# Input rows loaded in parts of 112 and 4, 96 and 6 partitions, and a new order of ScalarE's work in the first stage

### What does this kernel compute?

```python
# token stage: windows of 9 rows
key = x_win @ W_key;  qry = x_ctr @ W_qry
score = tanh(qry[:, :, None, :] + key + b) @ v      # (8, 742, 9)
h = sum over the window of x_win * softmax(score)   # (8, 742, 64)
# attention with sigmoid, on the layernorm of h
h = h + sigmoid((n @ q_weight) @ n.T) @ n           # n = layernorm(h)
# mixture of 16 experts, the two best of each row
h = h + sum over e of dispatch[e] * ((silu(n2 @ w1[e]) * (n2 @ w2[e])) @ w3[e])
```

### What was edited?

Each load of 116 partitions becomes one of 112 and one of 4, each of 102 becomes one of 96 and one of 6, so a pair has six loads and not three. ScalarE takes the second pair's `x_t` copy from VectorE. ScalarE's order becomes, for each pair from the second: copy `x_t`, a tanh third of the first pair, then the projection's results. The waits follow from this.

```diff
+XA, XB = 112, 96
@@ SyncE
             for b in range(2):
                 xb = x[2 * p + b]
-                rows = bass.AP(xb.tensor, xb.offset, [[C, KW], [TW * C, NT - 1], [1, C]])
-                sp.dma_start(xk[:, p, 0:NT - 1, b, :], rows).then_inc(x_loaded[p], 16)
-            rows = bass.AP(x.tensor, x.offset + (2 * p * L + (NT - 1) * TW) * C, [[C, TL + WIN - 1], [L * C, 2], [1, C]])
-            sp.dma_start(xk[0:TL + WIN - 1, p, NT - 1, :, :], rows).then_inc(x_loaded[p], 16)
+                for lo, n in ((0, XA), (XA, KW - XA)):
+                    rows = bass.AP(xb.tensor, xb.offset + lo * C, [[C, n], [TW * C, NT - 1], [1, C]])
+                    sp.dma_start(xk[lo:lo + n, p, 0:NT - 1, b, :], rows).then_inc(x_loaded[p], 16)
+            for lo, n in ((0, XB), (XB, TL + WIN - 1 - XB)):
+                rows = bass.AP(x.tensor, x.offset + (2 * p * L + (NT - 1) * TW + lo) * C, [[C, n], [L * C, 2], [1, C]])
+                sp.dma_start(xk[lo:lo + n, p, NT - 1, :, :], rows).then_inc(x_loaded[p], 16)
@@ ScalarE
         def tokens_out(p):
             act.wait_ge(xt_ps, p + 1)
-            act.wait_ge(k_ps, p - 1)
+            if p > 1:
+                act.wait_ge(k_ps, p - 1)
...
         projected(0)
-        tokens_out(2)
-        projected(1)
-        tanhs(0, 0)
-        tokens_out(3)
-        projected(2)
-        tanhs(0, 1)
-        projected(3)
-        tanhs(0, 2)
+        for p in range(1, NPAIR):
+            tokens_out(p)
+            tanhs(0, p - 1)
+            projected(p)
@@ TensorE
         def tokens_t(p):
-            pe.wait_ge(x_loaded[p], 48)
-            if p >= 2:
-                pe.wait_ge(xt_first, p - 1)
+            pe.wait_ge(x_loaded[p], 96)
+            if p == 2:
+                pe.wait_ge(xt_first, 1)
+            elif p > 2:
+                pe.wait_ge(xt_sb, p - 2)
...
-            if p < 2:
-                pe.wait_ge(xt_first, p + 1)
+            if p == 0:
+                pe.wait_ge(xt_first, 1)
             else:
-                pe.wait_ge(xt_sb, p - 1)
+                pe.wait_ge(xt_sb, p)
@@ VectorE
-        for p in range(2):
-            dve.wait_ge(xt_ps, p + 1)
-            nc.vector.tensor_copy(x_t[:, p, 0:BK], ps[:, 6 * p, 0:BK])
-            nc.vector.tensor_copy(x_t[:, p, BK:L], ps[:, 6 * p + 1, 0:L - BK]).then_inc(xt_first, 1)
+        dve.wait_ge(xt_ps, 1)
+        nc.vector.tensor_copy(x_t[:, 0, 0:BK], ps[:, 0, 0:BK])
+        nc.vector.tensor_copy(x_t[:, 0, BK:L], ps[:, 1, 0:L - BK]).then_inc(xt_first, 1)
```

### What did one profiled run look like?

One profiled execution on the slowest core, in us unless ns is written; L12 is line 12 of the kernel. 1 busy time (PEld: TensorE's weight loads), 2 busy tenths in 40 slices (PEclk: granted clock), 3 DMA queues, 4 the chain that ended last, 5 costly groups with the idle time before them and its releaser, 6 DMA issues.

```text
span 514.7 us, 8304 instructions
## 1 busy us (share of the span) xinstructions
PE 477.5 (93%) x2384; PEld 283.6 (55%) x2384; DVE 331.6 (64%) x594; ACT 230.4 (45%) x355; POOL 182.1 (35%) x144
## 2 busy tenths in 40 slices
PE   5576867989999999999999999999999999999995
PEld 4333547646666666656554555555555555555552
DVE  1769993655444577687877666666666666666663
ACT  1297744645555455533435343334343334343331
POOL 1000240767333341363433332324242324342323
PEclk9798895999999999999999999999999999999998
DMA  2392011021222221543433242433232423334330
GB/s 60 75 174 35 1 30 32 1 44 41 67 71 55 68 76 49 131 117 78 128 88 91 84 118 89 103 81 99 79 104 80 112 81 99 89 92 95 97 89 21
DMA packets 62508, 40.19 MB, mean 78 GB/s; under 512 B 45076, under 2 KB 61460, under 8 KB 62484
## 3 DMA queue, kind: packets, MB, share of 16 engines
q1 hardware_dynamic: 61904, 39.82, 30.9%
q10 hardware_dynamic: 580, 0.07, 0.1%
HBM read 30.31 MB, written 3.42 MB: 66 GB/s over the span
## 4 chain that ended last, share of the span: by engine, by line
PE 77%; DVE 8%; ACT 5%; SPq 3%; POOL 2%; issue 2%; DMA 2%; DVEq 0%; POOLq 0%
PE ps L907 20%; PE ps L917 18%; PE ps L908 17%; PE ps L792 7%; PE ps L803 7%; PE ps L926 2%; ACT th L491 2%; SPq L222 2%; DVE th L1022 1%; POOL ln_sq L394 1%; PE ps L744 1%; SPq L224 1%; DVE band_a L1057 1%; DMA xk<-in_x 1%; PE ps L827 1%
## 5 line engine op out<-in xcount | busy, mean ns | idle before, releaser
L624 ACT ACTIVATE sil<-ps 128x496 f32<-128x496 f32 x192 | 112.2, 585 | 180.7 <-PE ps L908 180.6
L1292 DVE TENSOR_TENSOR prod<-sil,ps 128x496 f32<-128x496 f32 x192 | 128.6, 671 | 95.9 <-ACT sil L624 90.3
L907 PE MATMUL ps<-x,w_hi 128*128 (+1 forms) x384 | 158.5, 413 | 1.0 <-DVE prod L1292 1.0
L439 POOL TENSOR_TENSOR acc<-acc,res 128x496 f32<-128x496 f32 x72 | 92.4, 1283 | 168.8 <-DVE res L1302 168.8
L908 PE MATMUL ps<-x,w_lo 128*128 (+1 forms) x384 | 148.8, 388 | 0.0
L907 PEld LDWEIGHTS ps<-x,w_hi 128*128 128x128 f32 x384 | 72.1, 188 | 76.9 <-DVE prod L1292 59.1
L917 PE MATMUL ps<-prod,w_s 128*64 128x496 f32 x384 | 101.0, 605 | 0.4 <-DVE prod L1292 0.4
L908 PEld LDWEIGHTS ps<-x,w_lo 128*128 128x128 f32 x384 | 72.3, 188 | 10.6
L562 ACT ACTIVATE att<-ps 108x744 f32<-108x744 f32 (+1 forms) x56 | 43.4, 790 | 49.1 <-PE ps L792 49.1
L1302 DVE TENSOR_TENSOR res<-ps,db 128x496 f32<-128x496 f32 x84 | 56.2, 669 | 1.4 <-PE ps L917 1.4
L803 PE MATMUL ps<-att,xs 108*64 108x372 f32 (+1 forms) x224 | 46.1, 499 | 0.9 <-DVE o_t L1138 0.5
(11 more groups left out here) (137 smaller groups left out, 437.2 us busy)
## 6 DMA issues: line engine op xcount, KB each, us to landing
db<-dt_d SPq DMA_DIRECT2D x192, 124.0 KB, 2.8
xs<-xn_all SPq DMA_DIRECT2D x16, 189.0 KB
x<-x_s SPq DMA_DIRECT2D x8, 371.0 KB, 2.9
w_f<-in_L_ffn_w SPq DMA_DIRECT2D x4, 512.0 KB
xk<-in_x SPq DMA_DIRECT2D x8, 174.0 KB
h_d<-h_s SPq DMA_DIRECT2D x8, 162.0 KB
h_c<-h_d SPq DMA_DIRECT2D x12, 96.0 KB, 2.1
out<-fin SPq DMA_DIRECT2D x12, 96.0 KB, 2.1
```

The source lines that it names most:

```text
L439: nc.gpsimd.tensor_tensor(acc[:], acc[:], res[p % 2][:], ALU.add).then_inc(add_done, 1)
L624: nc.scalar.activation(sil[e % 2][:], ps[:, e % 2, 0:CH], ACT.Silu).then_inc(sil_done, 1)
L907: nc.tensor.matmul(ps[:, 2 * j + k, 0:CH], w_hi[j][:, e, :], xc, start=True, stop=False)
L1292: tt(prod[e % 4][:], sil[e % 2][:], ps[:, 2 + e % 2, 0:CH], ALU.mult).then_inc(prod_done, 1)
```

### What were the times without the change?

| | |
|---|---|
| median of 3 runs | 517.26 us |
| the profiled execution | 516.44 us, span 514.7 us |
| TensorE busy | 477.5 us (93%) |
| VectorE busy | 331.6 us (64%) |
| ScalarE busy | 230.4 us (45%) |
| ScalarE tanh of one third (L491) | 12 instructions, mean 2082 ns |
| x_t copies of one pair on ScalarE (L472, L473), from 21.66 us | 0.84 us together |
| engines' idle time before TensorE's transposes of xk (L660), ended by the loads of xk | 7.1 us, 4 times |
| VectorE busy from 48 to 66 us | 17.19 of 18 us |
| TensorE busy from 96 us to the end | 409.74 of 419 us |

### What happened to the run time?

Run time went down by 0.95%.

The changed kernel takes 512.47 us (median of 4 runs, 511.81 to 513.0) against 517.38 us before: a ratio of 0.9905, 95% interval 0.9888 to 0.9922, so 4.9 us less. The profiled execution took 512.46 us, with a span of 510.7 us, 4.0 us under the span before. The profiled execution before took 516.44 us, 0.9 under that median, so the two traces account for 4.0 of the 4.9 us. A run can be disturbed (one further on took 907.67 us where nine others took 514): ratios leave such runs out, medians do not.

A forecast was written before the change was run, and what follows sets the result against it. The first 40 us waited for input rows, and TensorE, nearly full after 96 us, would pass the gain on: 4.9 us at the third pair's sums plus some tenths, 5.2 us, 517.26 to 512.0 us, range 509.8 to 514.4.

The forecast's parts named there:

- The main step: Input loads in the head: parts of 112 and 96 partitions use all sixteen DMA engines, at two to three times the rate.
- The last pair's rows: Input loads in the head: the last pair lands near 13 us, no longer near 25.
- The sum: Whole kernel: 4.9 us at the third pair's sums plus some tenths from earlier tanh thirds, 5.2 us, 517.26 to 512.0.
- The strongest way to a slower kernel: Load queue: without better spread, twelve more issues of some 0.5 us put the last pair 6 us later; near 521 us; slower 0.06.
- The milder one: Head: small weight and bias loads share busy DMA engines and delay the first projection by about 1 us; slower overall 0.06.
- the new order as a part of the gain: Head: second pair's copy on ScalarE spares VectorE a 5.11 us stand; with earlier rows, sums follow kx at 13.1.
- The earlier start: VectorE's first pair's sums start right behind kx at 13.1 us, before at 17.09.
- 13.9 us of work: ScalarE from 13.1 us: three x_t copies (0.85 us each), three tanh thirds (2.08) and three projections (1.7).
- 1.9 us of waits: ScalarE before the last kx at 28.9 us: about 1.9 us waiting for the first sums and the last projection.
- The shift to the end: After 96 us TensorE is busy 409.7 of 419 us, untouched, so the head's gain reaches the end whole.
- The few tenths granted to the earlier tanh thirds: Around the third pair's sums: the second pair's tanh thirds come relatively earlier, worth some tenths of a us.

### Why the time was right, and which steps were not

The four kernels, by their traces. kx is the projection result that ScalarE copies out for each of the four pairs of sequences; the last kx is the end of that copy for the fourth pair. From it VectorE makes a pair's sums in three thirds, and a tanh third is ScalarE's tanh of one of them. The softmax is the start of VectorE's first copy of scores. The traces of the second and third kernel are of executions of 514.3 and 522.1 us.

| | last kx, us | first softmax, us | time, us | ratio |
|---|---|---|---|---|
| before | 33.73 | 41.11 | 517.4 | |
| loads split, old order | 25.90 | 33.76 | 512.0 (509.0, 509.7, 514.3, 514.3) | 0.9874 |
| new order, old loads | 34.71 | 41.38 | 519.1 | 1.0027 |
| both, the change | 29.71 | 36.38 | 512.5 | 0.9905 |

Times are medians; the median of the kernel before is that of the changed kernel's measurement, and each ratio is against the kernel before in the same measurement.

**The cause.** The split of the loads makes the kernel faster, and the new order on ScalarE adds nothing to it; with extra matmuls in both kernels it takes 4.6 us away, and in the head of the traces some 4. With loads of 112 and 96 partitions, and their rests of 4 and 6, the DMA engines were 68% busy in the first 20 us and moved 137 GB/s (from 2 to 12 us, with the input loads nearly alone, 73% and 162); with 116 and 102 partitions they were 30% busy at 66 GB/s (32% and 69); cut as 58 and 58, 51 and 51, they were 16% busy at 34 GB/s and the kernel took 539.6 us. With the split loads alone the ratio to the kernel before was 0.9874 (0.9814 to 0.9934), with the new order alone 1.0027 (1.0005 to 1.0049).

The Trainium skill, "DMA: Bandwidth & Descriptors", section "Why a DMA increments its semaphore by 16 and not by 1", says that a load runs on the largest number of engines up to 16 that divides the outermost dimensions of both its patterns. Worked out from it, an estimate: 4 engines for 116 partitions, 6 for 102, 16 for 112 and 96, 2 for 58 and 3 for 51. By that rule, the trace agrees: 4 to 6 of 16 engines is 25 to 38% beside the measured 30%, and 2 to 3 of 16 is 13 to 19% beside the measured 16%.

**The time.** 512.0 us was forecast with a range of 509.8 to 514.4, and 512.47 was measured. The main step, that parts of 112 and 96 partitions use far more DMA engines, at two to three times the rate, held: 2.1 times. The last pair's rows were to land near 13 us, and the DMA share had fallen to 14% by 13 to 14 us. TensorE waited 7.1 us for rows in four stretches before, and in none after the change. That the time came out so close is in part luck. The sum gave 5.2 us; the two traces show 4.0, and the medians 4.9, as the profiled execution before was 0.9 us faster than its median.

**The strongest way to a slower kernel**, twelve more issues holding up the last pair, to 521 us, did not come. The 24 issues took SyncE until 11.6 us and the 12 of before until 23.1: an issue of 116 partitions took a median of 1.16 us, one of 112 or 4 partitions 0.42 us. Where the parts did spread badly, in 58 and 58 partitions, the kernel took 539.6 us, so this way was priced too low. The milder one (the small weight and bias loads delayed by busy DMA engines) did not come either: ScalarE, which waits for the bias load, could go on at 8.65 us, before at 9.56.

**The step that failed: the new order as a part of the gain.** The prediction counted ScalarE's x_t copy (the transposed inputs) for the second pair, and with it VectorE's earlier start, among what brings the gain. The earlier start came as forecast (13.03 us, forecast 13.1) and brought nothing over the old order: with the split loads alone VectorE started 2.2 us later, and the first softmax came 2.6 us earlier. The third pair's sums wait for the first pair's scores, those wait until all four pairs are projected, and the new order makes this later. Before the last kx ScalarE now does three tanh thirds and three x_t copies, in the old order two and two, and the third and fourth projections on TensorE wait for copies that stand behind one and two of these thirds. In the changed kernel TensorE stood idle 2.87 us before the third projection and 1.62 us before the fourth, for that copy; in the old order with the split loads it did not wait before the third and waited 1.26 us before the fourth.

In the old order with the split loads the last kx was done 12.1 us after the first (13.83 to 25.90 us), in the new order 16.8 us after it. By the durations in the traces, an estimate, one tanh third (2.08) and one x_t copy (0.85) more are 2.9 of the 4.7 us between, and the rest is waiting.

For the order's price in time, both kernels were given the same extra matmuls before the first attention inputs, on one chip: 509.64 us in the old order and 514.23 in the new, 4.6 us (4.5 between the spans of the two traces). Without those matmuls the price is less sure: of the four runs with the split loads alone two lay 2.8 and 3.5 us under the changed kernel's 512.47, and two 1.8 us over it. The sum had been made of the work that ScalarE has to do in the new order, and was never made for the old order with the faster loads.

**A term of the sum that was mis-sized.** From the first kx to the last, ScalarE was to need 13.9 us of work and 1.9 us of waits (for the first sums and the last projection), so 15.8 us; it took 16.8 (12.92 to 29.71 us). The waits were the term that was too small: 2.05 us for the first sums and 1.7 us (0.55 and 1.17) for the third projection, which the sum had put at nothing. The work was about 1 us less than counted, which made up for half of that. TensorE reached the third projection late, and its two groups of matmuls took 2.42 and 2.26 us, at a granted clock of 0.62 after an idle stretch of 2.87 us. With six pairs of matmuls put into that stretch they took 1.52 and 1.42, at a clock of 1.00, ScalarE did not wait there, and 15.1 us passed between the first and the last kx. The third pair's sums then started at 32.83 us, not 33.80; forecast was 32.9.

**The shift to the end** held but for some tenths: 4.0 us at the third pair's sums (forecast 4.9), 4.7 at the first softmax, 4.3 at the first attention transposes, 4.0 in the span. The few tenths granted to the earlier tanh thirds were 0.7: before, ScalarE copied the first scores at 39.43 us, behind three thirds, 1.6 us after the third pair's sums had started, and after the change at 33.80, together with them.

**What stays open.** The loads alone and the full change as it is were not timed side by side; the comparison of the two orders rests on the pair with the extra matmuls and on the traces of the head. The changed kernel with six pairs of matmuls before its third projection was timed beside the loads alone, at 511.19 us and a ratio of 0.9878, the same as theirs (0.9874). Why two of four runs with the loads alone took 514.3 us is shown only as far as the granted clock goes, below. Which part of the new order costs most, the copy's move or the tanh thirds between, was not tried apart.

### What carries over to other kernels?

Look at the DMA share while a kernel waits for its loads: a share far under full with one queue busy all the time suggests that each load runs on few engines, and a few partitions moved to a load of their own can double the rate (here 66 to 137 GB/s). Once a stage's inputs come faster, work the sum again for the old order of the work too, since an engine that feeds another (here ScalarE's x_t copy, TensorE's projection) should not first do work that nobody waits for. An earlier start of an engine counts only if the last of its waits moves as well.

### What did the runs show of the hardware that was not expected?

**SyncE is held longer by loads that spread badly.** SyncE was held 1.16 us by a load of 116 partitions (median of 8, up to 3.5) and 0.42 us by the parts of 112 and 4 (median of 16), for the same bytes per pair. Cut into 58 and 58 partitions, the first four took 8.12 us together, cut into 112 and 4 they took 1.73. Why an issue waits was not tried.

**One program falls into different stretches of low clock.** The granted clock is at full (2.4 GHz) when TensorE ends its score matmuls, and reads 0.50 (1.2 GHz) after the wait for the attention inputs. How long it stays there differs. Busy time by stretch of the changed kernel:

```profile
72.00:76.00 4.00, 2.20 (x13) 2.21 (x13) 1.32 (x2) 0.61 (x2) 0.00 (x0) 0.50 0.34 74
...
88.00:92.00 4.00, 3.48 (x33) 3.14 (x31) 2.94 (x2) 3.66 (x6) 4.00 (x1) 0.91 0.00 0
```

and of the kernel with the split loads alone, in its profiled run of 514.3 us:

```profile
72.00:76.00 4.00, 4.00 (x24) 4.00 (x23) 1.00 (x2) 2.64 (x3) 0.00 (x0) 0.50 0.44 97
...
92.00:96.00 4.00, 4.00 (x13) 1.98 (x14) 1.57 (x2) 1.39 (x2) 2.73 (x2) 0.50 0.02 4
96.00:100.00 4.00, 4.00 (x23) 2.39 (x19) 1.85 (x7) 1.83 (x4) 3.04 (x2) 0.82 0.01 1
```

The first is back near full after 88 us, the second only after 96. Of the latter kernel, the runs of 514.3 us had a mean granted clock of 0.958, those of 509.7 and 509.0 us 0.971 and 0.975: the same program, 5 us apart. The Trainium skill, "TensorE: Matmul & The Clock Gate", section "HAM oscillation — how this bites in real kernels", describes such waits for a DMA that leave TensorE cold for the work behind them; the trace agrees, with 0.50 behind the wait for the attention inputs in both kernels.

**Keeping TensorE busy in a wait does not have to pay.** Twelve pairs of matmuls before the attention inputs moved the fall of the clock from about 72 to about 76 us, and it fell again near 100 us, after TensorE had been busy only 2.04 of 4 us; the changed kernel with them took 514.2 us (ratio 0.9933, 0.9911 to 0.9955) against 0.9905 (0.9888 to 0.9922) without.
